# A small language-model layer on one core: its tiles placed anew in on-chip memory, and its rank projection done with four matmuls in place of six

## The chip, the cores and the metric

One Trainium2 chip, of which the program uses one core. The metric is the device time of one execution in microseconds; three runs of the kernel before gave 281.59, 281.72 and 282.27, so its median is 281.72.

## The reference, cut to what matters

A layer over 16 sequences of 128 tokens, 256 wide: a token embedding with a rank-16 correction, a gated linear attention block, and a feed-forward block with 8 experts; each block takes a layer-normed input and is added to the residual.

```python
h = base_weight.T[x] + lora_A[x] @ lora_B                     # rank 16
n = layernorm(h)
q, k, v, g = n @ Wq, n @ Wk, n @ Wv, n @ Wg                   # 256, 256, 512, 512 columns
gk = log_sigmoid(n @ gk_w1 @ gk_w2 + gk_b2) / 16              # rank 16 between the two
b  = cumsum(gk, within a chunk of 64)
o  = causal linear attention of q*exp(b), k*exp(-b), v        # 4 heads, chunk 64, state carried on
h  = h + (rmsnorm(o) * g_norm * silu(g)) @ Wo
e  = position // 16                                           # 8 experts, 16 positions each
h  = h + (silu(layernorm(h) @ w1[e]) * (layernorm(h) @ w3[e])) @ w2[e]
```

## The kernel before, in words

**Two-part products.** The matrices are float32. Each operand of a product is split into a high part (a copy in the rounded matmul format, `_hi`) and a low part (what is left, `_lo`), and `split_mm` (lines 1031 to 1038) forms hi·hi, hi·lo and lo·hi, which are the lines 1035, 1036 and 1037 of every profile row. ScalarE makes the high part (`copy`, line 502), VectorE or GpSimd the low part by a subtraction.

**The stages.** The sequences go in 8 pairs. An opening (lines 1146 to 1165) gathers the embeddings of pair 0. Then `step(i)` runs for i = 0 to 7, on every engine, in an order written out by hand; while step i does the projections of pair i (`fw`), it does the attention values, norm and transposes of pair i-1 (`bk`), the output projection, residual and second norm of pair i-2 (`cc`), and the embedding of pair i+1 (`en`). A closing (lines 1271 to 1296) ends the last pairs, and the expert stage follows: for each of 8 experts, six chunks of `up` (gate and up product) and `down` (product with w2, two chunks behind). Steps 2 to 6 have all four parts.

**TensorE's order in a full step** (lines 1167 to 1265): transposes of the normed `xn` (line 1175); output projection of half 0 of pair i-2 (12 matmuls of 256 columns), `scores`, output projection of half 1 (12); two transposes of the gathered rank columns (line 1202); the rank projection `x @ gk_w1` into `lr_ps[:, 1, :]` (6 matmuls, lines 1213 and 1214); q and k (24 matmuls of 256 columns, weights `wa_*`, streamed `x_*`); `lora` (line 1185, reads `lr_x` and `lr_w`); `values` half 0 (line 1088); `xt2` (line 1076); `gates` (line 1129, reads `lr_x`, `lr_w`, gives z); `output_gate` half 0 (6 matmuls of 512 columns, here `x_*` are the loaded weights and `wa_*` is streamed); `values` half 1; `v_proj` half 0 (6 of 512 columns); the cumulative sum (line 1253); `o_transpose` half 0 (line 1117); `v_proj` half 1 and `output_gate` half 1 (12 of 512); `o_transpose` half 1.

**What hangs on what in a step.** `lr_ps` (16 partitions, two halves of 256 columns: the embedding's rank columns and the rank projection) is copied by ScalarE into `lr_x[0:16]`, copied again into `lr_x[64:80]`, and VectorE writes the low part to `lr_x[32:48]` (line 883); the other rows hold 1.0, one of them carrying the bias. `lora` and `gates` contract over the 81 rows so filled (`LK`). VectorE then adds `lora` to the gathered rows (`Hres`, line 892), and takes statistics; GpSimd forms the inverse deviations (`rstd`, line 451, then `rr` for the heads, line 439); VectorE makes `gk` (line 793) and the gated heads `og` (line 775); `og` goes to `o_transpose`. On ScalarE the high part of the transposed heads, two exponentials of the cumulative sum, a table load (line 505) and `silu` half 0 (line 534) follow `o_transpose` half 0; the next step's output projection waits for that `silu` (line 1064).

```python
            def split_mm(out, w_pairs, x_pairs):
                n = len(w_pairs)
                for k, ((wh, wl), (xh, xl)) in enumerate(zip(w_pairs, x_pairs)):
                    mm(out, wh, xh, start=k == 0, stop=False)
                    mm(out, wh, xl, start=False, stop=False)
                    last = mm(out, wl, xh, start=False, stop=k == n - 1)
```

**Where tiles lie.** Tiles are placed in the order of their `sb(...)` lines (79 to 135), each at a multiple of 32 bytes. From that order and the sizes, the byte at which a partition's part begins, by its rest modulo 128, is: `ident`, `mask`, `cum_w` 0; `wa_hi`, `wa_lo`, `wo_*`, `raw*`, `e_*` 64; `G`, `Hres`, `xn`, `x_*`, `lr_x`, `v_sb`, `sg`, `qg`, `kg`, `am` 32; `og`, `o_*`, `xn2`, `x2_*` 0. A row of `wa_*` has 1552 columns, 6208 bytes, which is 48.5 times 128; its first 16 columns are the rank weights. So the q, k, g and v columns begin at 0 for the first half of the contraction and at 64 for the second, beside `x_*` at 32.

**Opening.** VectorE sets the constants (lines 699 to 705), clamps the token ids (708 to 712), and later takes `lr_w`'s low part, `wa_lo` of the q and k columns (722) and `lr_x`'s low part (820). GpSimd makes `ident`, `mask` and `cum_w` and issues the two first gathers (401). ScalarE copies `lr_w`, then `wa_hi` of the rank, q and k columns (512, 514), then `lr_x`.

Of the kernel before, what the change touches and what calls it, by code (L numbers as in the profile page):

```python
# [17 lines left out]
B, S, D = 16, 128, 256  # L18
# [6 lines left out]
P = 128  # L25
# [17 lines left out]
LK = 2 * BLK + RANK + 1  # L43
# [21 lines left out]
def layer_kernel(nc, ids, table, w_attn, w_o, low_rank, g_norm, w13, w2,  # L65
# [5 lines left out]
    with ctx:  # L71
# [9 lines left out]
        cum_w = sb("cum_w", [P, P])
        minus_half = sb("minus_half", [P, 8])

        lr_w = sb("lr_w", [3 * BLK, 2, D], f32r)
        gn_sb = sb("gn_sb", [P, 1])
        wa_hi = sb("wa_hi", [P, KT, WCOLS], f32r)
        wa_lo = sb("wa_lo", [P, KT, WCOLS], f32r)
        wo_hi = sb("wo_hi", [P, H, D], f32r)  # L90
# [9 lines left out]
        G = sb("G", [P, 2, TW])  # L100
        Hres = sb("Hres", [P, B, D])
# [22 lines left out]
        am = sb("am", [P, 2, 2, 2, P])
        sq = sb("sq", [P, NV])
# [16 lines left out]
        lr_raw = sq[0:3 * BLK, :].rearrange("p (a n) -> p a n", a=2)  # L142
# [3 lines left out]
        def lr_in_bank(b):  # L146
            return b[0:RANK, :].rearrange("p (a n) -> p a n", a=2)
# [20 lines left out]
        wa_hi_done, wa_lo_done, ones_done = sem("wa_hi_done"), sem("wa_lo_done"), sem("ones_done")  # L168
        wa_g_lo_done = sem("wa_g_lo_done")
# [858 lines left out]
        def _(pe):  # L1028
# [138 lines left out]
            def step(i):  # L1167
# [27 lines left out]
                def rank_transposes():  # L1195
# [199 lines left out]
```

## Time and profile before

| | us |
|---|---|
| median of 3 runs | 281.72 |
| profiled execution, its own time | 282.63 |
| its span, first to last instruction | 279.8 |
| TensorE matmul busy | 266.5 (95%) |
| weight loads busy | 242.6 (87%) |
| VectorE, ScalarE, GpSimd busy | 217.1, 180.2, 116.4 |

The profiled execution is one run; what lies between its span and its own time (2.8 us) is around the first and last instruction. PE is TensorE's matmuls, PEld its weight loads, DVE VectorE, ACT ScalarE, POOL GpSimd, SP the engine that issues most DMAs. Matmuls are pipelined, so their busy times overlap; the distance from one start to the next (the pitch) tells how fast a row of them goes.

### The profile page before, as it was taken

Reading aid. Unit: us, or ns where it says so; the run is one execution under the profiler, and the core shown is the slowest. Engines: PE = TensorE matmul, PEld = TensorE weight load, DVE = VectorE, ACT = ScalarE, POOL = GpSimd, SP = SyncE. Lnnn points to the kernel's source line nnn. Section 1 sums busy time; section 2 is a strip of 40 time slices with the busy share of each in tenths; the row PEclk is TensorE's granted clock in tenths of the full one; section 3 lists DMA queues with packets and bytes.
Section 4 is the critical chain, followed back from the end, with each engine's and each line's share of the span. In section 5 each row is a group of like instructions: output and inputs, shape, how many; then the busy total and the mean of one; then the engine's idle time right before and its main releaser. Section 6 shows DMA issues by size and latency. Waiting matters only on the chain.

```text
span 279.8 us, 6207 instructions
## 1 busy us (share of the span) xinstructions
PE 266.5 (95%) x2012; PEld 242.6 (87%) x2012; DVE 217.1 (78%) x455; ACT 180.2 (64%) x360; POOL 116.4 (42%) x144
## 2 busy tenths in 40 slices
PE   6687999999999999999999899999999999999994
PEld 6566798988979889889899789999999999999993
DVE  3634857787797878887975877598999999899852
ACT  4472767575874884767759542477777777777631
POOL 5333134145253461351602233365566566566400
PEclk9997999999999999999999999999999999999999
DMA  4673552102103011021000002933849476550210
GB/s 125 176 272 159 137 225 33 46 2 41 40 1 62 15 25 52 0 40 37 0 10 30 0 6 86 378 117 106 287 153 312 178 246 190 203 189 0 75 39 37
DMA packets 11490, 28.89 MB, mean 103 GB/s; under 512 B 1392, under 2 KB 6000, under 8 KB 11472
## 3 DMA queue, kind: packets, MB, share of 16 engines
q1 hardware_dynamic: 10704, 26.44, 27.4%
q0 software_dynamic: 768, 2.23, 4.6%
q8 instruction: 9, 0.15, 0.2%
q14 instruction: 9, 0.07, 0.1%
HBM read 24.47 MB, written 4.19 MB: 102 GB/s over the span
## 4 chain that ended last, share of the span: by engine, by line
PE 82%; issue 7%; DVE 5%; ACT 3%; POOL 1%; DMA 1%; DVEq 0%; POOLq 0%
PE bank L1035 19%; PE bank L1037 17%; PE bank L1036 17%; PE bank L1326 5%; PE bank L1325 5%; PE bank L1088 4%; PE bank L1328 3%; PE bank L1141 3%; PE bank L1117 3%; PE bank L1253 2%; DMA og<-table,ids_ok 1%; PE bank L1175 1%; PE bank L1076 1%; DVE og L775 1%; ACT x_hi L502 1%
## 5 line engine op out<-in xcount | busy, mean ns | idle before, releaser
L491 POOL TENSOR_TENSOR e_lo<-raw,e_hi 128x512 fp32r<-128x512 f32 (+1 forms) x42 | 54.1, 1293 | 35.6 <-ACT e_hi L502 35.4
L1035 PE MATMUL bank<-x_hi,e_hi 128*128 (+1 forms) x176 | 49.9, 283 | 0.4 <-DVE x_lo L976 0.4
L1037 PE MATMUL bank<-x_hi,e_lo 128*128 (+1 forms) x176 | 48.9, 278 | 0.0
L1036 PE MATMUL bank<-x_lo,e_hi 128*128 (+1 forms) x176 | 48.9, 278 | 0.0
L502 ACT ACTIVATE e_hi<-raw 128x512 fp32r<-128x512 f32 (+2 forms) x96 | 46.9, 495 | 0.1
L1013 DVE TENSOR_TENSOR o_lo<-og,o_hi 128x256 fp32r<-128x256 f32 x40 | 33.8, 845 | 5.6 <-ACT o_hi L502 4.6
L1035 PEld LDWEIGHTS bank<-x_hi,e_hi 128*128 128x128 f32 x176 | 33.1, 188 | 1.5 <-DVE x_lo L976 0.6
L1036 PEld LDWEIGHTS bank<-x_lo,e_hi 128*128 128x128 f32 x176 | 33.1, 188 | 0.0
L1037 PEld LDWEIGHTS bank<-x_hi,e_lo 128*128 128x128 f32 x176 | 33.1, 188 | 0.0
L502 ACT ACTIVATE o_hi<-og 128x256 fp32r<-128x256 f32 (+1 forms) x48 | 20.1, 419 | 19.0 <-DVE og L1005 18.8
L984 DVE TENSOR_TENSOR e_lo<-raw,e_hi 128x256 fp32r<-128x256 f32 (+1 forms) x42 | 29.5, 703 | 0.0
L1326 PE MATMUL bank<-e_lo,o_hi 128*128 128x256 f32 (+1 forms) x96 | 28.5, 297 | 0.0
L1325 PE MATMUL bank<-e_hi,o_hi 128*128 128x256 f32 x96 | 28.0, 291 | 0.4 <-DVE o_hi L1013 0.4
L1035 PE MATMUL bank<-wa_hi,x_hi 128*128 128x512 f32 x64 | 27.2, 425 | 0.9 <-DVE Hres L892 0.9
L1037 PE MATMUL bank<-wa_hi,x_lo 128*128 128x512 f32 x64 | 25.8, 404 | 0.0
L1036 PE MATMUL bank<-wa_lo,x_hi 128*128 128x512 f32 x64 | 25.7, 402 | 0.0
L678 ACT ACTIVATE am<-bank 128x256 f32<-128x256 f32 (+1 forms) x48 | 18.0, 375 | 11.8 <-PE bank L1037 11.6
L1005 DVE TENSOR_TENSOR og<-am,bank 128x256 f32<-128x256 f32 (+1 forms) x48 | 19.9, 415 | 7.2 <-ACT am L678 6.4
L1035 PE MATMUL bank<-x_hi,wa_hi 128*128 128x256 f32 (+1 forms) x80 | 22.8, 285 | 0.4 <-DVE x_lo L858 0.3
L1037 PE MATMUL bank<-x_hi,wa_lo 128*128 128x256 f32 (+1 forms) x80 | 22.6, 283 | 0.0
L1036 PE MATMUL bank<-x_lo,wa_hi 128*128 128x256 f32 (+1 forms) x80 | 22.4, 280 | 0.0
L1328 PE MATMUL bank<-e_hi,o_lo 128*128 128x256 f32 x80 | 22.3, 279 | 0.0
(122 smaller groups left out, 688.4 us busy)
## 6 DMA issues: line engine op xcount, KB each, us to landing
raw<-w SPq DMA_DIRECT2D x16, 768.0 KB, 5.1
raw<-w SPq DMA_DIRECT2D x8, 640.0 KB, 5.3
scratch<-Hres SPq DMA_DIRECT2D x8, 256.0 KB, 2.1
sg<-scratch SPq DMA_DIRECT2D x8, 256.0 KB, 3.9
out<-v_sb SPq DMA_DIRECT2D x8, 256.0 KB, 2.7
raw<-w_attn SPq DMA_DIRECT2D x2, 512.0 KB, 5.4
raw<-w_attn SPq DMA_DIRECT2D x1, 528.0 KB, 3.8
raw<-w_o SPq DMA_DIRECT2D x1, 512.0 KB, 4.0
```

The source lines that it names most:

```text
L491: nc.gpsimd.tensor_tensor(e_lo[:, a:a + n], raw[1 - s][:, a:a + n], e_hi[:, a:a + n].bitcast(f32), ALU.subtract).then_inc(w13_lo_done, 1)
L502: return nc.scalar.activation(dst, src, ACT.Copy)
L678: nc.scalar.activation(s_act[0:r, w:w + ET], gu_ps[c % 3][0:r, 0:ET], ACT.Silu).then_inc(act_done, 1)
L984: nc.vector.tensor_tensor(e_lo[0:r, a:a + n], raw[1 - s][0:r, a:a + n], e_hi[0:r, a:a + n].bitcast(f32), ALU.subtract).then_inc(w2_lo_done, 1)
L1005: nc.vector.tensor_tensor(h32[0:r, w:w + ET], s_act[0:r, w:w + ET], up, ALU.mult).then_inc(mul_done, 1)
L1013: nc.vector.tensor_tensor(low, h32[0:r, w:w + ET], h_hi[0:r, w:w + ET].bitcast(f32), ALU.subtract).then_inc(hlo_done, 1)
L1035: mm(out, wh, xh, start=k == 0, stop=False)
L1036: mm(out, wh, xl, start=False, stop=False)
L1037: last = mm(out, wl, xh, start=False, stop=k == n - 1)
L1325: mm(y, h_hi[:, h], e_hi[:, a:a + D], start=c == 0, stop=False)
L1326: last = mm(y, h_hi[0:r, h], e_lo[0:r, a:a + D], start=False, stop=c == FC - 1)
L1328: last = mm(y, h_lo[:, h], e_hi[:, a:a + D], start=False, stop=False)
```

## The change

Tiles are made in another order. By it, and by the sizes, `ident`, `mask`, `cum_w`, `x_*`, `x2_*`, `o_*`, `lr_x`, `kg`, `am`, `xn`, `xn2`, `og`, `Hres`, `G`, `sg` begin at 0 modulo 128; `wa_*`, `wo_*`, `e_*`, `raw*`, `lr_w`, `wr`, `qg`, `v_sb` at 64. The rank weights leave `wa_*`, whose rows become 1536 columns (6144 bytes, 48 times 128). For `x2_*`, `o_*`, `e_*` and `wo_*` the two rests are those of before.

The rank weights get a tile `wr` of 48 columns: the high part in columns 0 to 15, zeros, the low part in 32 to 47. One matmul of `wr` with `x_hi` and one with `x_lo`, for each half of the contraction, give four matmuls in place of six; the result has 48 partitions, of which 0 to 15 hold the high weights' product and 32 to 47 the low weights'. `lr_x` and `lr_w` grow from 96 to 128 partitions, so that `gates` adds both by contracting over 113 rows in place of 81. ScalarE's copy of `lr_ps` becomes two copies where a step has both halves (16 partitions and 48 partitions, 256 columns each). In the opening VectorE sets `lr_x` in two memsets and `wr` in one, ScalarE copies `wr`'s high part behind `wa_hi`, and VectorE subtracts its low part before `wa_lo`.

```diff
-LK = 2 * BLK + RANK + 1
+RW = BLK + RANK
+LK = 3 * BLK + RANK + 1
...
+        x_hi = sb("x_hi", [P, KT, PT], f32r)
...
+        half_line = sb("half_line", [P, 16])
+        wa_hi = sb("wa_hi", [P, KT, WCOLS - RANK], f32r)
+        wa_lo = sb("wa_lo", [P, KT, WCOLS - RANK], f32r)
...
+        lr_w = sb("lr_w", [4 * BLK, 2, D], f32r)
+        wr = sb("wr", [P, KT, RW], f32r)
...
-            copy(wa_hi[:, :, 0:WQK], wa_raw[:, :, 0:WQK]).then_inc(wa_hi_done, 1)
+            copy(wa_hi[:, :, 0:WQK - RANK], wa_raw[:, :, RANK:WQK]).then_inc(wa_hi_done, 1)
+            act.wait_ge(pads_done, 1)
+            copy(wr[:, :, 0:RANK], wa_raw[:, :, 0:RANK]).then_inc(wr_done, 1)
...
-                    copy(lr_x[0:RANK, parts, :], lr_ps[:, parts, :]).then_inc(lrx_hi_done, 1)
+                    if parts.start == 0:
+                        last = copy(lr_x[0:RANK, 0, :], lr_ps[0:RANK, 0, :])
+                    if parts.stop == 2:
+                        last = copy(lr_x[0:RW, 1, :], lr_ps[:, 1, :])
+                    last.then_inc(lrx_hi_done, 1)
...
-            nc.vector.memset(lr_x[:, :, :].bitcast(f32), 1.0).then_inc(ones_done, 1)
+            nc.vector.memset(lr_x[0:2 * BLK, :, :].bitcast(f32), 0.0).then_inc(ones_done, 1)
+            nc.vector.memset(lr_x[2 * BLK:, :, :].bitcast(f32), 1.0).then_inc(ones_done, 1)
+            nc.vector.memset(wr[:, :, :].bitcast(f32), 0.0).then_inc(pads_done, 1)
...
+            dve.wait_ge(wr_done, 1)
+            nc.vector.tensor_tensor(wr[:, :, BLK:RW], wa_raw[:, :, 0:RANK], wr[:, :, 0:RANK].bitcast(f32),
+                                    ALU.subtract).then_inc(wr_done, 1)
...
-                    split_mm(lr_ps[:, 1, :], weights(0, RANK), tokens(0, PT)).then_inc(
-                        opening["rank"] if opened(j) else lrx_done, 1)
+                    if opened(j):
+                        pe.wait_ge(wr_done, 2)
+                    for k in range(KT):
+                        mm(lr_ps[:, 1, :], wr[:, k, :], x_hi[:, k, :], start=k == 0, stop=False)
+                        last = mm(lr_ps[:, 1, :], wr[:, k, :], x_lo[:, k, :], start=False, stop=k == KT - 1)
+                    last.then_inc(opening["rank"] if opened(j) else lrx_done, 1)
```

## Rows read from the trace of the kernel before

**Rows 1.** The page: the chain that ended last, by engine.
```profile
PE 82%; issue 7%; DVE 5%; ACT 3%; POOL 1%; DMA 1%; DVEq 0%; POOLq 0%
```

**Rows 2.** Waits of weight loads, steps 2 to 6: total us, times, longest.
```profile
PEld bank L1253 <- DVE gk L793: 1.7, 5, 0.3
PEld bank L1117 <- DVE og L775: 1.2, 5, 0.2
```

**Rows 3.** Expert stage: us, PE, PEld, DVE, ACT, POOL, PEclk, DMA share, GB/s.
```profile
177.00:279.00 102.00, 99.07 (x797) 94.62 (x795) 85.92 (x154) 68.78 (x180) 54.08 (x42) 1.00 0.48 165
```

**Rows 4.** Timeline of step 6, all engines: start us, us, what [idle before <-releaser].
```profile
127.09 0.59 ACT L502 ACTIVATE lr_x<-bank 16x512 fp32r<-16x512 f32 x1 [3.44 <-PE bank L1037]
128.43 0.68 DVE L883 TENSOR_TENSOR lr_x<-bank,lr_x 16x512 fp32r<-16x512 f32 x1
129.62 0.73 DVE L743 TENSOR_SCALAR xn<-Hres,mv,rstd 128x256 f32 x2 [0.51 <-POOL rstd L431]
130.48 0.69 DVE L892 TENSOR_TENSOR Hres<-G,bank 128x512 f32 x1
134.07 1.01 POOL L439 TENSOR_TENSOR rr<-ms,minus_half 128x4 f32<-128x4 f32 x1
134.57 0.69 DVE L793 SCALAR_TENSOR_TENSOR gk<-bank,lsig 128x512 f32<-128x512 f32 x1 [0.32 <-ACT lsig L547]
135.18 1.12 DVE L775 SCALAR_TENSOR_TENSOR og<-bank,rr,sg 128x128 f32<-128x128 f32 x4
136.35 0.66 PE L1117 MATMUL bank<-ident,og 128*128 128x128 f32 x4
139.93 0.60 ACT L534 ACTIVATE sg<-bank 128x512 f32<-128x512 f32 x1
140.58 0.39 PE L1035 MATMUL bank<-wo_hi,o_hi 128*128 128x256 f32 x1
```

**Rows 5.** Timeline of TensorE alone, for pitches, in the same columns.
```profile
126.90 0.28 PE L1035 MATMUL bank<-x_hi,wa_hi 128*128 128x256 f32 x1
...
129.75 0.41 PE L1185 MATMUL bank<-lr_w,lr_x 81*128 81x256 f32 x2
...
266.31 0.28 PE L1036 MATMUL bank<-x_lo,e_hi 128*128 x1
...
267.61 0.28 PE L1325 MATMUL bank<-e_hi,o_hi 128*128 128x256 f32 x1
...
268.30 0.28 PE L1035 MATMUL bank<-x_hi,e_hi 128*128 x1
...
269.66 0.28 PE L1325 MATMUL bank<-e_hi,o_hi 128*128 128x256 f32 x1
```

**Rows 6.** Timeline of steps 0, 1 and 7, in the same columns.
```profile
21.68 0.47 PE L1185 MATMUL bank<-lr_w,lr_x 81*128 81x256 f32 x2 [1.65 <-DVE lr_x L883]
36.40 0.69 DVE L892 TENSOR_TENSOR Hres<-G,bank 128x512 f32<-128x512 f32 x1 [1.79 <-PE bank L1185]
148.74 0.60 ACT L543 ACTIVATE lsig<-bank 128x512 f32<-128x512 f32 x1 [0.23 <-PE bank L1129]
```

**Rows 7.** Timeline of the opening, in the same columns.
```profile
1.76 0.48 DVE L704 MEMSET lr_x<- 96x512 f32 x1
2.53 0.17 DVE L708 TENSOR_SCALAR ids_f<-ids_raw 128x16 f32<-128x16 int32 x1 [0.27 <-DMA ids_raw<-ids]
2.75 0.67 POOL L387 TENSOR_SCALAR_AFFINE_SELECT cum_w<-cum_w 64x128 f32<-64x128 f32 x2
2.94 0.17 DVE L712 TENSOR_SCALAR ids_ok<-ids_f 128x16 int32<-128x16 f32 x1
4.04 1.22 POOL L401 DMA_INDIRECT og<-table,ids_ok  x1 [0.61 <-POOL cum_w L387]
8.11 0.27 ACT L502 ACTIVATE lr_x<-bank 16x128 fp32r<-16x128 f32 x1 [1.34 <-PE bank L1149]
8.41 0.28 DVE L820 TENSOR_TENSOR lr_x<-bank,lr_x 16x128 fp32r<-16x128 f32 x1 [0.35 <-ACT lr_x L502]
```

More of the change, by code:

```diff
@@ L81, in layer_kernel @@
         cum_w = sb("cum_w", [P, P])
[L82 to L89, printed above, removed]
+        x_hi = sb("x_hi", [P, KT, PT], f32r)
+        x_lo = sb("x_lo", [P, KT, PT], f32r)
+        x2_hi = sb("x2_hi", [P, E * KT * ET], f32r)
+        x2_lo = sb("x2_lo", [P, E * KT * ET], f32r)
+        o_hi = sb("o_hi", [P, 2, H, P], f32r)
+        o_lo = sb("o_lo", [P, 2, H, P], f32r)
+        lr_x = sb("lr_x", [4 * BLK, 2, PT], f32r)
+        kg = sb("kg", [P, KT, PT])
+        am = sb("am", [P, 2, 2, 2, P])
+        xn = sb("xn", [P, 2, D])
+        xn2 = sb("xn2", [P, 2, D])
+        og = sb("og", [P, 2, NV])
+        sq = sb("sq", [P, NV])
+        lsig = sb("lsig", [P, 2 * D])
+        gk = sb("gk", [P, 2, D])
+        e_pos = sb("e_pos", [P, KT, PT])
+        e_neg = sb("e_neg", [P, KT, PT])
+        Hres = sb("Hres", [P, B, D])
+        G = sb("G", [P, 2, TW])
+        sg = sb("sg", [P, 2, NV])
+        half_line = sb("half_line", [P, 16])
+        wa_hi = sb("wa_hi", [P, KT, WCOLS - RANK], f32r)
+        wa_lo = sb("wa_lo", [P, KT, WCOLS - RANK], f32r)
         wo_hi = sb("wo_hi", [P, H, D], f32r)
         wo_lo = sb("wo_lo", [P, H, D], f32r)
-        raw = [sb(f"raw{s}", [P, RAW]) for s in range(2)]
         e_hi = sb("e_hi", [P, RAW], f32r)
         e_lo = sb("e_lo", [P, RAW], f32r)
+        raw = [sb(f"raw{s}", [P, RAW]) for s in range(2)]
+        lr_w = sb("lr_w", [4 * BLK, 2, D], f32r)
+        wr = sb("wr", [P, KT, RW], f32r)
+        qg = sb("qg", [P, KT, PT])
+        v_sb = sb("v_sb", [P, 2, NV])
+        minus_half = sb("minus_half", [P, 8])
+        gn_sb = sb("gn_sb", [P, 1])
         ids_raw = sb("ids_raw", [P, B], i32)
@@ L553, in _ @@
                 act.wait_ge(of(t, opening["lrx"], lrx_done), 1)
-                copy(lr_x[0:RANK, 0, cols], src[:, 0, cols]).then_inc(of(t, opening["lrx_hi"], lrx_hi_done), 1)
+                copy(lr_x[0:RANK, 0, cols], src[0:RANK, 0, cols]).then_inc(of(t, opening["lrx_hi"], lrx_hi_done), 1)
                 act.wait_ge(of(t, opening["lrx_hi"], lrx_hi_done), 1)
-                copy(lr_x[2 * BLK:2 * BLK + RANK, 0, cols], lr_x[0:RANK, 0, cols].bitcast(f32)).then_inc(
+                copy(lr_x[3 * BLK:3 * BLK + RANK, 0, cols], lr_x[0:RANK, 0, cols].bitcast(f32)).then_inc(
                     of(t, opening["lrx_dup"], lrx_dup_done), 1)
@@ L577, in step @@
                     act.wait_ge(wa_v_in, 16)
-                    copy(wa_hi[:, :, WQKG:], wa_raw[:, :, WQKG:]).then_inc(wa_hi_done, 1)
+                    copy(wa_hi[:, :, WQKG - RANK:], wa_raw[:, :, WQKG:]).then_inc(wa_hi_done, 1)
                     act.wait_ge(opening["rank"], 1)
-                    copy(lr_x[0:RANK, 1, :], lr_ps[:, 1, :]).then_inc(opening["rank_hi"], 1)
+                    copy(lr_x[0:RW, 1, :], lr_ps[:, 1, :]).then_inc(opening["rank_hi"], 1)
                     act.wait_ge(opening["rank_hi"], 1)
-                    copy(lr_x[2 * BLK:2 * BLK + RANK, 1, :], lr_x[0:RANK, 1, :].bitcast(f32)).then_inc(opening["rank_dup"], 1)
+                    copy(lr_x[3 * BLK:3 * BLK + RANK, 1, :], lr_x[0:RANK, 1, :].bitcast(f32)).then_inc(opening["rank_dup"], 1)
                     act.wait_ge(wa_g_in, 16)
-                    copy(wa_hi[:, :, WQK:WQKG], wa_raw[:, :, WQK:WQKG]).then_inc(wa_hi_done, 1)
+                    copy(wa_hi[:, :, WQK - RANK:WQKG - RANK], wa_raw[:, :, WQK:WQKG]).then_inc(wa_hi_done, 1)
                     log_sigmoid(0)
```

64 lines of the change are left out of this document (22 added, 42 removed).

## The prediction, written before the result was known

> **What bounds the kernel now.** I read the page first, then the waits, then the timelines. By the chain that ended last, 82% of the span is TensorE's matmuls [rows 1]: it looks as if each nanosecond saved on TensorE came off the end. The waits of the weight loads say otherwise for the steps: in steps 2 to 6 each step's cumulative sum waited for VectorE's `gk` (1.7 us over 5) and its transposes for `og` (1.2 us over 5) [rows 2]. The matmul rows hide that, since a matmul still runs while the next weight load waits.
>
> The timeline of step 6 [rows 4] shows a second chain beside TensorE's, without slack. VectorE ends `xn` (line 743) at 129.62 + 0.73 = 130.35; `lora` starts at 129.75 and takes 0.41 [rows 5], to 130.16, and its landing lets `Hres` start at 130.48. From there statistics and GpSimd's powers follow until `rr` ends at 134.07 + 1.01 = 135.08; `og` starts at 135.18 and ends at 136.30; TensorE transposes it at 136.35, 0.05 later. Behind that, on ScalarE, come copy, exponentials, table load and `silu`, which ends at 139.93 + 0.60 = 140.53; the next step's output projection starts at 140.58, again 0.05 later. So a full step is VectorE, GpSimd and ScalarE from `Hres` to the output projection, and TensorE alone only from there to the residual. What TensorE saves in between is kept only as far as it brings `Hres` forward. The expert stage is the other way round: 99.07 of 102.00 us are matmuls, VectorE has 16 us to spare [rows 3].
>
> **The change part by part.**
>
> *Rank.* Two of six matmuls go in each of 8 steps. They stream the same 256 columns as those of q and k behind them, of which 24 start from 126.90 to 129.75 [rows 5]: 2.85/24 = 0.119 us each, so 0.24 us a step. The weights become 48 columns wide; those of q and k have 128 at the same pitch, so it costs nothing. `lora` and `gates` contract over 113 rows, not 81: both lie under the 128 rows of the matmuls around, so none.
>
> *Placement, q and k.* Their 118.8 ns are at streamed tile and weights 32 bytes apart. The expert stage already has the 64 bytes that q and k get: there 11 starts from 266.31 to 267.61 are 118.2 ns apart, and 12 from 268.30 to 269.66 113.3 [rows 5]. The same placement gives both, so 64 bytes apart permits the short pitch and does not ensure it. Bounds: 0.6 and 5.5 ns each; I take the middle, 3 ns, 24 x 3 = 0.07 us a step. So rank and q/k bring `lora` and `gates` forward by 0.31 us (0.25 to 0.37).
>
> A rule of the Trainium skill speaks against this part. "TensorE: Matmul & The Clock Gate", in "Step-by-step: what each phase is for", has two independent read ports, one for the streamed operand and one for the weights, so that loading the next weights takes nothing from the running matmul. By it the placement would give nothing, and the sum would be the first rival's. The two pitches of one placement in the trace leave this open.
>
> *Placement, 512 columns.* Here the streamed and the loaded tile change places. Bounds from the same two pitches: nothing, and twice 5.5 = 11 ns on each of 24 a step. They lie inside the other engines' chain (from `Hres` to `og`, and from the transposes to `silu`), so they count nothing; were that cover gone, 24 x 11 = 0.26 us a step.
>
> *What reaches the end, steps 2 to 6.* With `lora` 0.31 us earlier, VectorE is late next: it ends `xn` at 130.35. Its instructions start up to 0.08 before the one ahead ends (`og` at 135.18, `gk`'s end at 134.57 + 0.69 = 135.26), so `Hres` moves from 130.48 to between 130.27 and 130.35, by 0.13 to 0.21; I take 0.17. Nothing earlier on that chain moves: the residual and norm ahead of `xn` hang on the output projection. `lora` itself also waits for `lr_x`'s low part, which ends at 128.43 + 0.68 = 129.11, 0.33 before 129.44; it covers the move just so. The rest of the chain keeps its length, so 5 x 0.17 = 0.85 us.
>
> *Steps 0, 1, 7.* Here TensorE is waited for. In step 1 VectorE idles 1.79 us before `Hres`, for `lora`; in step 7 ScalarE idles 0.23 for `gates`; in step 0 `lora` waits for `lr_x`, which stands behind the log-sigmoid, that is, behind `gates` [rows 6]. All 0.31 go through (if in step 7 nothing else on ScalarE stands ahead; its table load follows the same copies, which move along): 3 x 0.31 = 0.93. The closing's waits go from engine to engine; 0 to 0.1, I take 0.
>
> *ScalarE's second copy.* The copy of 512 columns takes 0.59; one of 128 takes 0.27 [rows 4, 7], so one of 256 about 0.38, and two in a pipeline about 0.68: 0.1 more a step. They start 0.24 earlier, and VectorE reads the result only at 128.43, 0.75 after the present end of the copy. Hidden; without that cover 6 x 0.1 = 0.6. The gathers and the stores on GpSimd's and SP's queues wait for the same `Hres` and residual as before.
>
> *Opening.* VectorE's memset of `lr_x` takes 0.48 whatever its partitions, so twice: 0.44 more by their starts, and `wr`'s (96 columns against 512) about 0.1. VectorE now waits 0.27 for the ids ahead of 2.53, which takes up as much of it, so `ids_ok` ends not at 2.94 + 0.17 = 3.11 but at about 3.4. GpSimd's last mask ends at 2.75 + 0.67 = 3.42, and the gather starts at 4.04 [rows 7]: hidden by a hair; bounds 0 and 0.3. `wr`'s copy falls into ScalarE's 1.34 idle us, its subtraction (at most the 0.28 of line 820's) into VectorE's 0.35 [rows 7]. The wait that it adds on VectorE has `wa_lo` and line 820 behind it, and the same 0.35 cover both. I take 0.
>
> *Expert stage.* The rests of its four tiles stay, and so should its pitch: 0.
>
> *Sum:* 0.85 + 0.93 = 1.78 us less. The profiled execution took 282.63 for its span of 279.8: 280.85. It stands 0.91 above the median of 281.72; from the median, 279.94. The step's own ends: 3 x 0.25 + 5 x 0.13 - 0.3 = 1.1 and 3 x 0.37 + 5 x 0.21 + 0.1 = 2.3, so 279.4 to 280.6.
>
> **Rivals.**
>
> *The placement does nothing.* Pitches stay at 118.8; rank alone moves `lora` by 0.24. Steps 2 to 6 still give 0.85, the others 0.71: 1.56, so 280.2. For it: the unequal pitches of one placement. Against: the short pitch never appears in the q/k rows. The skill's rule on the two ports, above, would give this time.
>
> *Hidden almost wholly.* If in steps 2 to 6 `Hres` is held by VectorE's own order, and not by `lora`, those 0.85 vanish; with the opening's 0.1 to 0.3 on the path, 0.6 to 0.8 remain: 281.0. For it: only 0.13 us lie between `xn`'s end and `Hres`. Against: other instructions there follow without such a gap.
>
> *TensorE sets the end everywhere,* as the chain of waits has it. Then 16 x 0.118 = 1.9, q/k 192 x 5.5 ns = 1.1, and half of 11 ns for the 192 long ones, 1.1: 4.1, so 277.6. Against: the waits for `gk` and `og`.
>
> *Slower: the expert stage loses its short pitch.* Its place is the 797 matmuls after 177 us [rows 3], where nothing covers TensorE. Its tiles keep their rest by 128, but `e_hi` and `e_lo` lie elsewhere by larger powers of two. If the half at 113.3 goes to 118.2, that is 400 x 4.9 ns = 2.0 us, 281.9; if all go as far above the long pitch again, at 123, 797 x 7.3 = 5.8, 285.7. It decides from 4.5 ns on 400 matmuls. For it: the pitch has two levels for a reason that no row shows. Against: the relations by which the change is made are the same there.
>
> **How the numbers follow.** Forecast 0.43, placement without effect 0.24, hidden 0.19, TensorE everywhere 0.05, expert stage 0.09. Predicted time 279.9, its own range 279.4 to 280.6. For 8 in 10 I take 278.6 to 281.5: it holds the first three and leaves out the last two and a little of the third. What this measurement can tell from no change is about 0.3%, 0.85 us, so faster means below 280.87 and slower above 282.57. Faster: nearly all of the forecast and of the first rival, the third, a little of the hidden one: 0.69. Slower: most of the expert rival, 0.07. The rest, 0.24, the same.
>
> **What would show it.** In a full step: four rank matmuls; q/k pitch near 116 (or 113 or 118); `Hres` straight behind `xn`; `og`'s transposes still waiting for VectorE, now longer; the output projection still 0.05 behind `silu`; steps 2 to 6 shorter by about 0.17 each, step 1 by 0.3. In the opening the gather still at about 4.04. In the expert stage the two pitches in the same groups. The prediction is wrong if a full step shrinks by 0.3 or not at all, if the expert stage changes by over 0.5 us, or if the gather comes late.

## The result, and the profile after

The changed kernel took 280.27 us (median of 6 runs, 279.9 to 281.22); the kernel before, beside it, 281.94 (281.59 to 282.62). The ratio is 0.9944, 95% interval 0.9924 to 0.9965. 279.9 was forecast, so the time came out as predicted. Its terms did not: the opening was taken at nothing and cost up to 0.8 us, steps 2 to 6 gained 1.34 us where 0.85 was summed, and the errors nearly cancelled.

The table has the kernels of this study. "Steps 2 to 6" is the distance from the second to the seventh start of `Hres`, "first" the start of the first; these and the stage are of one profiled execution each, in us. Each ratio is to runs of the kernel before that were taken beside that kernel, so it is not a quotient of two medians of this table. The profiled execution of the changed kernel was the slowest of its 6 runs (281.22), that of its repeat e_after the fastest of 12 (279.5).

| kernel | median | ratio to before, 95% | first | steps 2 to 6 | expert stage |
|---|---|---|---|---|---|
| before | 281.94 | | 22.19 | 94.08 | 99.74 |
| changed | 280.27 | 0.9944 [0.9924, 0.9965] | 23.00 | 92.74 | 99.77 |
| changed, again (e_after) | 280.23 | 0.995 [0.9931, 0.9968] | 22.15 | 92.77 | 99.74 |
| e_open | 279.72 | 0.9935 [0.9905, 0.9965] | 22.04 | 92.75 | 99.78 |
| e_rank6 | 281.33 | 0.9988 [0.9965, 1.0012] | 22.98 | 93.49 | 99.75 |
| e_qk16 | 279.38 | 0.9898 [0.9864, 0.9932] | 22.75 | 92.77 | 99.74 |
| e_dve | 281.41 | 0.9995 [0.9977, 1.0013] | 22.25 | 94.01 | 99.78 |
| e_zero | 284.9 | 1.0135 [1.0103, 1.0167] | 22.45 | 93.70 | 102.44 |
| e_192 | 279.58 | 0.9919 [0.9893, 0.9945] | 22.17 | 93.15 | 99.94 |
| e_ffn | 279.08 | 0.9914 [0.9886, 0.9943] | 21.75 | 93.00 | 99.32 |
| e_ffn_warm | 280.76 | 0.9962 [0.9941, 0.9983] | 21.62 | 93.10 | 99.26 |
| e_ffn256 | 281.03 | 0.9976 [0.9956, 0.9997] | 21.72 | 92.81 | 100.94 |
| e_flip | 278.35 | 0.9865 [0.9841, 0.9888] | 21.86 | 92.93 | 98.19 |
| e_full | 275.0 | 0.9734 [0.9707, 0.976] | 21.96 | 92.95 | 95.27 |

The page of the changed kernel, the clock by slices of 7 us and the chain that ended last:

```profile
PEclk9996899999999999999999999999999999999999
PE 80%; issue 6%; DVE 5%; DMA 3%; ACT 3%; POOL 1%; DVEq 0%; POOLq 0%; SPq 0%
```

By the chain, TensorE still looks like the bound [rows 1]. The clock is at half (1.2 GHz) for 6.8 us from 23.2 us on, behind a stretch in which TensorE had waited 1.66 us for `lr_x`; in the kernel before that was 3.4 us from 23.1 on, and in the second profiled execution of the changed kernel it did not happen, though TensorE waited 1.66 us there too. From the first to the second `Hres` it took 14.68, 14.21 and 13.55 us in these three. So that stretch differs by up to 1.1 us between executions, and it is longest where the clock was at half longest. Whether the change has a part in it is not shown: the mean granted clock was 0.989 and 0.991 in the two sets of runs of the changed kernel, and 0.992 to 0.994 in the sets of the kernel before that were taken beside the variants.

Waits of the weight loads in steps 2 to 6 (total us, times, longest), and the timeline of step 6:

```profile
PEld bank L1130 <- DVE og L788: 2.0, 9, 0.2
PEld bank L1270 <- DVE gk L806: 1.6, 5, 0.3
```
```profile
126.79 0.28 PE L1048 MATMUL bank<-x_hi,wa_hi 128*128 128x256 f32 x1
...
129.40 0.28 PE L1050 MATMUL bank<-x_hi,wa_lo 128*128 128x256 f32 x1
129.51 0.40 PE L1198 MATMUL bank<-lr_w,lr_x 113*128 113x256 f32 x2
129.75 0.73 DVE L756 TENSOR_SCALAR xn<-Hres,mv,rstd 128x256 f32 x2 [0.51 <-POOL rstd L432]
130.41 0.68 DVE L905 TENSOR_TENSOR Hres<-G,bank 128x512 f32 x1
133.98 1.01 POOL L440 TENSOR_TENSOR rr<-ms,minus_half 128x4 f32<-128x4 f32 x1
134.32 0.69 DVE L806 SCALAR_TENSOR_TENSOR gk<-bank,lsig 128x512 f32<-128x512 f32 x1
135.02 1.13 DVE L788 SCALAR_TENSOR_TENSOR og<-bank,rr,sg 128x128 f32<-128x128 f32 x4
136.20 0.66 PE L1130 MATMUL bank<-ident,og 128*128 128x128 f32 x4
139.78 0.60 ACT L537 ACTIVATE sg<-bank 128x512 f32<-128x512 f32 x1
140.43 0.39 PE L1048 MATMUL bank<-wo_hi,o_hi 128*128 128x256 f32 x1
```

The 24 of q and k go from 126.79 to 129.51: 113.3 ns each, where they had 118.8 [rows 5]. `lora` now starts ahead of `xn`, and `Hres` 0.66 behind `xn`'s start where it was 0.86 [rows 4]: it starts 0.07 before `xn` ends, in VectorE's own order, and no longer waits for TensorE. Something else moved too: `gk` shows no wait for ScalarE any more (0.32 before) and starts 3.91 behind `Hres` in place of 4.09, so `og` starts 0.03 behind the end of `rr` where it was 0.10. From `Hres` to `og` it is 4.61 us in place of 4.70. Over the five periods, `Hres` closer behind `xn` gave about 0.97 us of the 1.34, and the shorter way from `Hres` to `og` about 0.40; 0.23 of that came in step 2, where `gk` had waited 0.66. Behind `og` nothing changed: 4.75 us to `sg` before, 4.76 after. The transposes wait more often for `og` (9 times, 5 before), as they should if TensorE runs ahead.

The opening:

```profile
1.76 0.48 DVE L711 MEMSET lr_x<- 64x512 f32 x1
2.41 0.48 DVE L712 MEMSET lr_x<- 64x512 f32 x1 [0.16 <-issue]
2.97 0.14 DVE L713 MEMSET wr<- 128x96 f32 x1
3.04 0.17 DVE L717 TENSOR_SCALAR ids_f<-ids_raw 128x16 f32<-128x16 int32 x1
3.46 0.17 DVE L721 TENSOR_SCALAR ids_ok<-ids_f 128x16 int32<-128x16 f32 x1
4.55 1.22 POOL L402 DMA_INDIRECT og<-table,ids_ok  x1 [1.16 <-DVE ids_ok L721]
7.03 1.22 DVE L732 TENSOR_TENSOR wa_lo<-raw,wa_hi 128x1024 fp32r<-128x1024 f32 x1
7.06 1.23 POOL L410 COPY ids_now<-ids_ok 128x2 int32<-128x2 int32 x1
9.11 0.98 POOL L415 DMA_INDIRECT G<-table,ids_now  x1 [0.81 <-POOL ids_now L410]
15.82 1.06 ACT L503 ACTIVATE wa_hi<-raw 128x1024 fp32r<-128x1024 f32 x1 [1.39 <-DMA raw<-w_attn]
23.00 0.69 DVE L905 TENSOR_TENSOR Hres<-G,bank 128x512 f32<-128x512 f32 x1 [0.66 <-PE bank L1198]
```

The gather is 0.51 late against [rows 7], and `Hres` 0.81. In the expert stage 92 us hold as many matmuls as before. The views are the windows from 176.5 to 268.5 us of before and of after (us, PE, PEld, DVE, ACT, POOL, PEclk, DMA share, GB/s):

```profile
176.50:268.50 92.00, 92.00 (x744) 88.34 (x745) 81.08 (x142) 65.97 (x173) 54.08 (x42) 1.00 0.52 180
```
```profile
176.50:268.50 92.00, 92.00 (x745) 88.34 (x745) 81.42 (x143) 66.42 (x174) 54.27 (x42) 1.00 0.52 177
```

Between the two profiled executions the start of the expert stage moved by 0.59 us, from 176.35 to 175.76: +0.81 to the first `Hres`, +0.46 to the second, -1.34 over steps 2 to 6, -0.51 from the seventh `Hres` on.

### The profile page after: what moved, and what is told of

The parts are those of the page before. It is cut to its first block, busy times and chain, and to the rows that moved or that the text cites. A ratio compares the mean times of both kernels' runs of the same rounds, so it can differ in the third digit from the quotient of the medians.

```text
span 279.2 us, 6185 instructions
## 1 busy us (share of the span) xinstructions
PE 265.6 (95%) x1996; PEld 241.9 (87%) x1996; DVE 217.8 (78%) x458; ACT 180.6 (65%) x367; POOL 117.2 (42%) x144
## 4 chain that ended last, share of the span: by engine, by line
PE 80%; issue 6%; DVE 5%; DMA 3%; ACT 3%; POOL 1%; DVEq 0%; POOLq 0%; SPq 0%
PE bank L1048 18%; PE bank L1049 16%; PE bank L1050 16%; PE bank L1343 5%; PE bank L1342 5%; PE bank L1101 4%; PE bank L1345 3%; PE bank L1130 3%; PE bank L1154 3%; PE bank L1270 2%; DMA raw<-w_attn 2%; DMA og<-table,ids_ok 1%; PE bank L1188 1%; DVE og L788 1%; PE bank L1089 1%
## 5 line engine op out<-in xcount | busy, mean ns | idle before, releaser
L1026 DVE TENSOR_TENSOR o_lo<-og,o_hi 128x256 fp32r<-128x256 f32 x40 | 34.7, 867 | 5.8 <-ACT o_hi L503 4.9
L1048 PE MATMUL bank<-wa_hi,x_hi 128*128 128x512 f32 x64 | 27.9, 435 | 0.9 <-DVE Hres L905 0.9
L997 DVE TENSOR_TENSOR e_lo<-raw,e_hi 128x256 fp32r<-128x256 f32 (+1 forms) x42 | 28.4, 677 | 0.0
L503 ACT ACTIVATE lr_x<-bank 48x256 fp32r<-48x256 f32 (+2 forms) x17 | 5.4, 353 | 22.9 <-PE bank L1230 20.4
L1343 PEld LDWEIGHTS bank<-e_lo,o_hi 128*128 128x128 f32 (+1 forms) x96 | 18.0, 187 | 2.1
```

The source lines that it names most:

```text
L503: return nc.scalar.activation(dst, src, ACT.Copy)
L997: nc.vector.tensor_tensor(e_lo[0:r, a:a + n], raw[1 - s][0:r, a:a + n], e_hi[0:r, a:a + n].bitcast(f32), ALU.subtract).then_inc(w2_lo_done, 1)
L1026: nc.vector.tensor_tensor(low, h32[0:r, w:w + ET], h_hi[0:r, w:w + ET].bitcast(f32), ALU.subtract).then_inc(hlo_done, 1)
L1343: last = mm(y, h_hi[0:r, h], e_lo[0:r, a:a + D], start=False, stop=c == FC - 1)
```

## The experiments

**The opening: ids first (e_open), and the changed kernel again (e_after).**

```diff
-            nc.vector.memset(lr_x[2 * BLK:, :, :].bitcast(f32), 1.0).then_inc(ones_done, 1)
-            nc.vector.memset(wr[:, :, :].bitcast(f32), 0.0).then_inc(pads_done, 1)
-            nc.vector.memset(eps_sb[:, :], EPS).then_inc(eps_set, 1)
             dve.wait_ge(ids_in, 16)
...
+            nc.vector.memset(lr_x[2 * BLK:, :, :].bitcast(f32), 1.0).then_inc(ones_done, 1)
+            nc.vector.memset(wr[:, :, :].bitcast(f32), 0.0).then_inc(pads_done, 1)
+            nc.vector.memset(eps_sb[:, :], EPS).then_inc(eps_set, 1)
```

> The changed kernel with one difference: VectorE does the three operations on the token ids ahead of the second lr_x memset, the wr memset and the eps_sb memset. Theory (the added memsets delay the ids, these the first gather by 0.51 us, and that delay grows to 0.81 us by the first residual addition): ids_ok starts at 2.94 us again instead of 3.46, the first gather issues at about 4.04 instead of 4.55, the first Hres starts at about 22.2 instead of 23.0, and the kernel takes 279.3 to 279.8 us where the changed kernel took 280.27. Rival 1 (only the 0.51 us comes back, the rest is the wait for the second part of w_attn, which has another cause): Hres at 22.5, 279.8 us. Rival 2 (the opening is off the path that sets the end, since later steps absorb it): the time stays at 280.2 to 280.3 us.

> The changed kernel as it is, once more, beside its variants and on the same chip as they are. Every theory expects 280.0 to 280.5 us, the first Hres at 22.9 to 23.1 us and an expert stage of 99.8 us. It gives the kernel that the two others are read against.

The timeline of e_open's opening:

```profile
3.10 0.17 DVE L718 TENSOR_SCALAR ids_ok<-ids_f 128x16 int32<-128x16 f32 x1
4.19 1.22 POOL L402 DMA_INDIRECT og<-table,ids_ok  x1 [0.76 <-POOL cum_w L388]
6.71 0.18 POOL L410 COPY ids_now<-ids_ok 128x2 int32<-128x2 int32 x1
7.70 1.51 POOL L415 DMA_INDIRECT G<-table,ids_now  x1 [0.81 <-POOL ids_now L410]
```

In before, after and here, the gather starts 1.10, 1.09 and 1.09 us behind the start of `ids_ok`. So the ids were on the path before the change too, and the `cum_w` that the profile names as releaser here and in [rows 7] was not: its mask ended at about 3.4 in all three. That is the first 0.5 us; e_open got 0.36 of it back, since one added memset still stands ahead of the ids (`ids_ok` at 3.10, not at the 2.94 that was expected). The second part: with the gathers later, GpSimd's small copy `ids_now` meets VectorE's `wa_lo` and takes 1.23 us in place of 0.18, and the second pair of gathers goes out 1.4 later. The Trainium skill, "SBUF — State Buffer", section "SBUF: two separate sides", says that VectorE and GpSimd share a pair of ports that one holds for a whole instruction; the copy that ends with `wa_lo` (8.29 and 8.25) agrees. The copy took that long in all six kernels with the memsets in front (1.12 to 1.23 us, `wa_lo` starting 0.03 to 0.14 ahead of the copy), and in none of the eight others (0.18). These gathers then run beside the load of `w_attn` that `wa_hi` waits for; that they delay it is argued and not shown, and in two of the six kernels `wa_hi` did not wait at all.

How late that load lands differs between executions: with the changed opening `wa_hi` started at 15.82, 15.81, 14.99, 15.57, 14.13 and 14.11 us in six kernels, and `Hres` at 23.00, 22.98, 22.45, 22.75, 22.15 and 22.25, mean 22.60; in the seven kernels with the ids first `Hres` came at 21.62 to 22.17, mean 21.87. These means mix kernels measured on several chips. Among kernels measured together, the memsets in front cost 0.4 to 0.9 us (three against e_open), 0.4 and 0.5 (e_after against e_ffn and e_ffn_warm) and 0.1 (e_dve against e_192); against the one trace of the kernel before (22.19) they cost 0.81 in the first execution of the changed kernel and nothing in the second. So the theory of the full 0.8 holds for the first execution only. The end moved less surely: 280.23 and 280.27 with the memsets in front, 279.72 with the ids there, and the intervals overlap, so the rival by which later steps absorb it is not excluded.

**Rank alone undone (e_rank6).**

```diff
-                        mm(lr_ps[:, 1, :], wr[:, k, :], x_hi[:, k, :], start=k == 0, stop=False)
-                        last = mm(lr_ps[:, 1, :], wr[:, k, :], x_lo[:, k, :], start=False, stop=k == KT - 1)
+                        rank, wh, wl = lr_ps[0:RANK, 1, :], wr[:, k, 0:RANK], wr[:, k, BLK:RW]
+                        mm(rank, wh, x_hi[:, k, :], start=k == 0, stop=False)
+                        mm(rank, wh, x_lo[:, k, :], start=False, stop=False)
+                        last = mm(rank, wl, x_hi[:, k, :], start=False, stop=k == KT - 1)
```

> The changed kernel, placement and opening kept, with the rank product of six matmuls of 16 columns again in place of four of 48. Theory (in steps 2 to 6 VectorE, ScalarE and GpSimd set the pace from one Hres to the next, and TensorE's lead of rank -0.24 and q/k -0.12 us a step is worth more than the 0.21 us that Hres could move): TensorE comes 0.24 us later, of which 0.15 was surplus, so steps 2 to 6 get 0.09 us longer each (0.45), steps 0, 1 and 7 0.24 each (0.72): 281.4 us. Rival (rank does not pay: what the steps gained came from the placement alone): 280.3 us, Hres periods of steps 2 to 6 stay at 18.55 to 18.66 us. Rival (TensorE sets the end everywhere): 8 x 0.24, 282.2 us.

281.33 us: 1.1 of the 1.5 to 1.7 us are gone again, as the theory had it to 0.1 us; but steps 2 to 6 are 0.75 longer (0.45 expected), so the terms behind that sum were not as expected. Placement without rank keeps 0.59 of the 1.34 in the steps; at the end its 0.9988 of the kernel before cannot be told from no change. Waits of VectorE from 60 to 128 us (total us, times, longest), of after and of e_rank6:

```profile
DVE gk L806 <- ACT lsig L550: 0.4, 1, 0.4
```
```profile
DVE gk L806 <- ACT lsig L550: 1.6, 4, 0.6
```

TensorE's lead reaches the chain by two doors: `lora` to `Hres`, and `gates` over ScalarE's log-sigmoid to `gk`.

**What sets the pace of a full step (e_qk16, e_dve).** e_qk16 leaves out the products of q and k with `x_lo`; e_dve adds work to VectorE.

```diff
-                        last = split_mm(q_ps[:, m * PT:(m + 1) * PT], weights(COL_Q + m * P, P), tokens(0, PT))
+                        last = hi_mm(q_ps[:, m * PT:(m + 1) * PT], weights(COL_Q + m * P, P), tokens(0, PT))
```
```diff
+                    nc.vector.memset(idle[:, :], 0.0)
                     need(dve, mv_done, j)
```

> The changed kernel without the 8 matmuls of q and k per step that multiply by x_lo (16 of 24 are left, the products with the low part of x are missing in q and k): 8 x 113.4 ns = 0.91 us less on TensorE in each of 8 steps. Theory (in steps 2 to 6 Hres already starts straight behind xn, and the chain of VectorE, ScalarE and GpSimd from one Hres to the next sets the pace): steps 2 to 6 gain 0 to 0.1 us each, steps 0, 1 and 7 the 0.9 each: about 277.5 us, Hres periods of steps 2 to 6 at 18.5 to 18.66. Rival (TensorE still bounds a full step): 0.9 in each step, 273.0 us, periods of 17.7.

> The changed kernel with one VectorE memset of an unused 128x512 tile added right behind each residual addition Hres in the steps (the 64x512 memsets of the opening took 0.48 us, with a distance of 0.56 to the next instruction). Nothing waits for its tile. Theory (the chain of VectorE, GpSimd and ScalarE from one Hres to the next sets the pace of steps 2 to 6): the Hres periods of steps 2 to 6 grow by 0.45 to 0.6 us each, from 18.6 to 19.1, and the kernel by 2.5 to 4 us, to 282.7 to 284.2. Rival (TensorE or ScalarE sets the pace and VectorE has room): periods grow by under 0.15, the kernel by under 1 us.

0.91 us less of TensorE in each step left steps 2 to 6 where they were, 92.77 against 92.74 and 92.77: TensorE does not bound them any more. The rest of that expectation fell: step 7 gained 0.04 to 0.14 in place of 0.9 (45.31 us from the last `Hres` to the experts, 45.35 and 45.45 in the changed kernel). The time fell by 0.9, not by 2.8; it is the median of 4 runs that lie 2.5 us apart. The timeline of e_dve:

```profile
111.44 0.68 DVE L906 TENSOR_TENSOR Hres<-G,bank 128x512 f32 x1
112.18 0.48 DVE L908 MEMSET idle<- 128x512 f32 x1
112.58 0.69 DVE L746 BATCH_NORM_STATS2 stats<-Hres 128x6 f32 x2
116.33 1.13 DVE L789 SCALAR_TENSOR_TENSOR og<-bank,rr,sg 128x128 f32<-128x128 f32 x4 [0.18 <-POOL rr L441]
```

The memset takes 0.48, the statistics start 1.14 us behind `Hres` in place of 0.81, and `og` 4.89 in place of 4.64: 0.25 a step arrives, about half of what I expected and above what the rival allows. The kernel took 1.1 to 1.2 us more, where 2.5 to 4 were expected. VectorE is part of the pace; of the 0.48, 0.15 fell into its wait ahead of the statistics and 0.08 into room behind them.

**Does the distance matter at all (e_zero)?** Distance is the difference of the bytes at which two tiles begin in a partition, modulo 128 ("by 128") or modulo 256 ("by 256").

```diff
-        half_line = sb("half_line", [P, 16])
+        half_line = sb("half_line", [P, 32])
```

> The changed kernel with half_line 32 floats wide instead of 16, so that what TensorE streams and what it loads beside it stand 0 instead of 64 bytes apart by 128; weight rows and rank as in the changed kernel. Theory (the 64 bytes make the short q/k pitch): q/k goes from 114.4 ns back to about 118 ns in steps 2 to 6, rank from 114 to 118; that is 0.13 us of TensorE a step, within the surplus of 0.15, so the time stays within 0.4 us of the changed kernel's: 280.3 to 280.7 us. The expert stage stays at a mean of 116 ns. Rival 1 (the distance does not matter, the rows' multiple of 128 or the four matmuls give the short pitch): q/k stays at 113 to 114 ns and the time at 280.3. Rival 2 (the distance matters to every stream): the expert stage goes to 118 ns throughout, 322 fast pitches x 4.7 ns = 1.5 us more, 281.8 us.

Its timeline, 22 pitches of q and k, and its window of the expert stage:

```profile
126.38 0.28 PE L1048 MATMUL bank<-x_hi,wa_hi 128*128 128x256 f32 x1
...
129.02 0.28 PE L1049 MATMUL bank<-x_lo,wa_hi 128*128 128x256 f32 x1
```
```profile
176.50:268.50 92.00, 92.00 (x725) 88.38 (x724) 81.95 (x140) 65.97 (x172) 54.81 (x42) 1.00 0.53 178
```

Nearly all pitches of 256 columns became 120 ns, in q and k, the output projection and the expert stage, where not one of 758 was below 116. The kernel is 4.6 us slower than the changed one and slower than before. My theory had q and k right in sign and the expert stage wrong, and the steps did not hide it: steps 2 to 6 took 0.96 us more. The rival that had every stream depend on the distance is right, at 120 ns in place of its 118. The 512-column ones went the other way, from 233 to between 230 and 231. The rule on two independent read ports that the prediction weighed (the Trainium skill, "TensorE: Matmul & The Clock Gate", "Step-by-step: what each phase is for") doesn't agree with this: only addresses changed, and each 256-column matmul took 2 to 7 ns longer. The measurement decides.

**What chooses between 113.3 and 117.8 (e_192, e_ffn, e_ffn_warm, e_ffn256).** In the expert stage after the change (and before) the level changes exactly at the borders from up to down (at all 38 where TensorE did not wait), and stays in between; behind each expert's last down, where four matmuls take up to 314 ns, it begins at 118. At a border between the two, the tile loaded stands 0 apart from the tile that streams, for one matmul. In the timeline of the changed kernel, an up and then two downs begin: 12 pitches of 118, 18 near 114.

```profile
180.91 0.28 PE L1048 MATMUL bank<-x_hi,e_hi 128*128 128x256 f32 x1
...
182.32 0.28 PE L1342 MATMUL bank<-e_hi,o_hi 128*128 128x256 f32 x1
...
184.38 0.28 PE L1342 MATMUL bank<-e_hi,o_hi 128*128 128x256 f32 x1
```

```diff
+W2O = W13 + 16
+RAW = W2O + FC * D + 16
...
+        pad_o = sb("pad_o", [P, 16])
         o_hi = sb("o_hi", [P, 2, H, P], f32r)
...
+        pad_wo = sb("pad_wo", [P, 16])
         wo_hi = sb("wo_hi", [P, H, D], f32r)
```

(e_192: `half_line` of 48. e_ffn_warm: `keep_warm(12)` ahead of the stage. e_ffn256: `pad_o` and `pad_wo` of 48, `RAW` 32 larger.)

> The changed kernel with the ids operations ahead of the memsets, and half_line 48 floats wide: what streams and what is loaded stay 64 bytes apart by 128, but 192 (or 64) bytes in place of 64 (or 192) by 256, for the attention weights, the output weights and the expert weights at once. Theory A (only the distance by 128 counts): nothing changes, 512-column pitches of 233 ns, expert stage 99.75 us, time 279.5 to 279.9 us. Theory B (the distance by 256 counts too, as the kernel with o_hi moved by 64 and all weights behind it by 128 had 230.5 ns): the 512-column pitches go to 230.5 ns (24 a step x 2.6 ns = 0.06 us a step of TensorE, which steps 2 to 6 hide), q and k stay at 113 to 114.5, the expert stage's pitches no longer alternate between the two levels at each border, between 98.9 and 101 us for the stage, time 278.9 to 281 us.

> The changed kernel with the ids operations ahead of the memsets, and the expert stage placed anew: the w2 part of e_hi, e_lo and raw starts 64 bytes off the w13 part (0 by 128), o_hi and o_lo (which hold the gated hidden rows there) stand at 64 by 128 and wo_hi and wo_lo at 0, so that also at the borders between up and down what streams and what is loaded beside it are 64 bytes apart; in the changed kernel they are 0 apart for one matmul at each border. Theory A (the pitch of 113 or 118 ns is a state that a matmul with 0 apart can flip, and the border from up to down flips it each time): no flips any more, the whole expert stage stays at one of the two: 97.7 us at 113.4 (277.4 us in all) or 101.3 at 118 (281.1), where the changed kernel has 99.8; after the idle time in front of it, it begins at 118, so 118 is the likelier. Theory B (the flips at the border come from the change of the streamed shape or bank, whatever the placement): the pitches alternate as before, stage 99.8, 279.5 us. Rival (distance by 128 does not decide in the expert stage at all): the same 99.8 with other places of the flips.

> As e_ffn, and five more warm-up matmuls (12 in place of 7) in the wait of 0.69 us in front of the expert stage, so that its first matmul comes less than 0.15 us behind another one. Theory A1 (the state at the start is set by the idle time before, as rank and q/k begin at 118 ns behind an idle TensorE in steps 0 and 1 and mostly at 113 ns where they come straight behind transposes): the expert stage begins and, without flips, stays at 113.4 ns: 97.7 us, 277.4 us in all. Theory A2 (the start is 118 whatever comes before): 101.3 us, 281.1 us. Theory B (flips at each border as before): 99.8 us, 279.5 us. The five matmuls themselves end before x2_lo does and cost nothing.

> As e_ffn (ids ahead of the memsets, w2 at 0, o_hi and o_lo at 64, w13 at 64 by 128), with pads such that in the whole expert stage, at its borders too, what is loaded stands 192 by 256 behind what streams, for the high and the low parts alike; in e_ffn that was 192 in up and 64 in down, and e_lo stood at the other half of 256 than e_hi. The attention weights and the output weights stand to x and o as in the changed kernel by 256. Theory A (192 by 256 gives the short pitch, as up had it in e_ffn from the third up on): the whole stage at 113.4 ns, 97.7 us, time 277.4 us; 512-column pitches at 233 ns again. Theory B (which level a stream runs at is not set by the distance at all, only that it is not 120 ns): the two levels mix again, stage 99.2 to 99.9 us, time 279.0 to 279.7 us.

e_192 and e_ffn: the distance by 256 counts too. The 512-column pitches fell to between 230 and 231, as theory B of e_192 had it. But, against that theory, its expert stage went on alternating, and at the other border: a down, an up and the next down of its timeline begin with 6 pitches of 113 and 12 of 118 between them.

```profile
180.74 0.28 PE L1342 MATMUL bank<-e_hi,o_hi 128*128 128x256 f32 x1
...
181.42 0.28 PE L1048 MATMUL bank<-x_hi,e_hi 128*128 128x256 f32 x1
...
182.84 0.28 PE L1342 MATMUL bank<-e_hi,o_hi 128*128 128x256 f32 x1
```

Of the borders without a wait, all 38 from down to up flip the level there and none of the 38 from up to down, the reverse of the changed kernel, though by the order and sizes of the tiles the borders themselves are 0 apart by 256 in both. What differs is the distance around them: counted by 256 from the tile that streams to the one that is loaded, it goes from 192 in up to 64 in down in the changed kernel, and from 64 to 192 in e_192. In both, the level flips where the border leads from 192 to 64 (e_open and e_dve, placed as the changed kernel, miss it at one of 38). That is a pattern, and no cause of it is shown.

The stage of e_ffn stayed mixed, other than either of its theories said (up mostly 113.4, down 114 to 119). Moreover e_ffn had put `e_lo` at another rest by 256 than `e_hi`, so it decides nothing. e_ffn_warm began without a gap and still with 114 to 124 ns: theory A1 fell. Its median is 1.7 us above that of e_ffn, where its five matmuls were expected to cost nothing; the spans differ by 0.5 us in the median, and the rest stays unexplained. e_ffn256 is the clean form, with every pair and every border alike: all 758 pitches at 117.8, no flip, stage 100.94. Theory A of e_ffn (no 0 apart, no flip) holds there; theory A of e_ffn256 (this distance gives 113) fell.

**One flip per expert (e_flip).**

```diff
-            return (W2O + c * D, D)
+            return (W2O + c * D if c else W13, D)
+
+        def hcol(c):
+            return c % 3 * ET if c else 3 * ET + 16
```

> As e_ffn256, where every matmul of the expert stage ran at 117.8 ns and no border flipped the level; now exactly one border per expert has 0 apart again: the first chunk's w2 columns and its gated hidden rows are moved by 64 bytes (h to 0, w2 to 64 by 128; within this down they stay 64 apart), so that the border from up 2 to down 0 loads 0 apart from what streams; the border from down 0 to up 3 is 0 apart too, which in the changed kernel did not flip. Theory A (a border 0 apart from up to down flips the level, the level then stays until the stall at the last chunk of an expert, behind which TensorE begins at 118): up 2 of each expert at 118, everything from down 0 to the stall at 113.4: some 650 of 758 pitches short, 650 x 4.4 ns = 2.8 us less than the 100.94 of e_ffn256, stage 98.1, time 278.2 us. Theory B (the level is not set by the borders): 100.9 us as in e_ffn256, or a mixture at 99 to 100 that does not begin at down 0; time 279.5 to 281 us.

The timeline from the last down of an expert into the next chunk, and the window of the stage:

```profile
188.25 0.28 PE L1354 MATMUL bank<-e_hi,o_hi 128*128 128x256 f32 x1
188.46 0.38 PE L1355 MATMUL bank<-e_lo,o_hi 64*128 64x256 f32 x1
188.77 0.38 PE L1354 MATMUL bank<-e_hi,o_hi 128*128 128x256 f32 x1
189.08 0.38 PE L1355 MATMUL bank<-e_lo,o_hi 64*128 64x256 f32 x1
189.39 0.39 PE L1060 MATMUL bank<-x_hi,e_hi 128*128 128x256 f32 x1
189.62 0.28 PE L1061 MATMUL bank<-x_lo,e_hi 128*128 128x256 f32 x1
...
190.91 0.28 PE L1354 MATMUL bank<-e_hi,o_hi 128*128 128x256 f32 x1
...
191.60 0.28 PE L1060 MATMUL bank<-x_hi,e_hi 128*128 128x256 f32 x1
...
191.94 0.28 PE L1060 MATMUL bank<-x_hi,e_hi 128*128 128x256 f32 x1
```
```profile
176.50:268.50 92.00, 92.00 (x759) 88.39 (x758) 82.70 (x148) 66.20 (x176) 53.95 (x42) 1.00 0.51 173
```

From 189.62 to 190.91 eleven pitches of 117.3 ns; from 191.60 on 113, until the next stall. 626 of 757 are short, the stage takes 98.19 us (98.1 expected) and the kernel 278.35 (278.2 expected), faster than the changed kernel and than e_ffn256. The one flipping border leads from 192 to 64 by 256 here too, and the one behind it, from down 0 to up 3, from 64 to 192 and does not flip.

**Without the stall (e_full).**

```diff
-                    last = mm(y, h_hi[0:r, h], e_lo[0:r, a:a + D], start=False, stop=c == FC - 1)
+                    last = mm(y, h_hi[:, h], e_lo[:, a:a + D], start=False, stop=c == FC - 1)
```

> As e_flip, with two differences. The second product of each expert's last down uses all 128 rows, the 64 lower ones of its w2 low part being zeros, in place of 64 rows; in e_flip these four matmuls and the one behind them had pitches of 206, 313, 314, 309 and 224 ns, 0.79 us an expert above five of 115. And only expert 0 has the border 0 apart. Theory A (the switch between 128 and 64 rows makes the stall; the level of a pitch lasts as long as no stall and no border 0 apart comes): the pitches of these five become 113 to 118, TensorE needs up to 8 x 0.79 = 6.3 us less, and one flip in expert 0 keeps all later experts at 113.4 as far as TensorE runs without a gap; but VectorE was busy 11.16 us of each 12.0 there, so at most 0.8 us an expert can come: stage 92 to 96, time 272 to 276 us. Rival 1 (the stall is a wait of the last down for something else): pitches of 206 to 314 stay, and since the level falls back to 118 behind each of them with no later flip, the stage is 100.5, time 280.6 us. Rival 2 (VectorE becomes the bound almost at once): the stall goes, waits of TensorE take its place and bring the pitch back to 118: stage 97.5 to 98.5, time 277.5 to 278.5 us.

```profile
189.42 0.28 PE L1358 MATMUL bank<-e_hi,o_hi 128*128 128x256 f32 x1
189.53 0.28 PE L1359 MATMUL bank<-e_lo,o_hi 128*128 128x256 f32 x1
...
189.88 0.28 PE L1064 MATMUL bank<-x_hi,e_hi 128*128 128x256 f32 x1
```

The stall is gone, and past the end of the expert the pitch stays at 113, through a short wait (a pitch of 167 ns at 196.7), until a longer one of 311 ns at 198.7. From there on the level changes only where TensorE waited, up or down, and not at each wait; 329 are short, 449 long. VectorE, 93% busy there, now holds TensorE up at times. The stage is 95.27 us, inside the 92 to 96 expected, and the kernel takes 275.0, the best of the study.

## Why the prediction came out as it did

*Rank, 0.24 us a step: right* (0.78 us before, 0.54 after, in step 6). Undoing it alone cost 1.1 us of the end.

*Placement, q and k, 3 ns a pitch: the mechanism right, the size not one number.* 64 apart permits 113.3 and does not ensure it, as the prediction put it: 113.3 in six of eight steps after, 117.7 in two, and the other way round in e_ffn256, with 117.7 in seven of eight at the same distances. It is a level that a stage enters, not an average, and taking the middle described no step. The first rival (no effect) is out, by e_zero. The short level of q and k itself was worth little: steps 2 to 6 of e_ffn256 took 92.81 us against 92.74.

*512 columns: nothing gained, right* (233 before and after). With other distances, 0 apart among them, 230 to 231 was to be had.

*ScalarE's second copy: hidden, right:* `lora` starts straight behind q and k.

*Steps 2 to 6, 0.17 each: mis-sized.* They gained 1.34, 0.27 each. `Hres` moved 0.20 in step 6, inside the 0.13 to 0.21. The failed sentence is "the rest of the chain keeps its length": `gk` waited 0.32 for ScalarE in the row itself [rows 4], that wait hung on `gates`, and `gates` had moved. It gave 0.09 in step 6 and 0.40 over the five periods.

*Steps 0, 1, 7, 0.31 each: step 7 mis-sized, steps 0 and 1 not to be read.* From the seventh `Hres` on the two profiled executions gained 0.51 and 0.41. What steps 0 and 1 gave cannot be told from the opening and the clock: the second `Hres` came 1.27 later than before in one execution and 0.70 earlier in the other, where the sum has 0.62 earlier.

*Opening, "hidden by a hair", 0: wrong, and the step that failed.* It cost 0.8 in the profiled execution, and between 0.1 and 0.9 among kernels measured together. The prediction took the releaser that the profile named, GpSimd's mask, for the one that counted, and had the ids up to 0.3 late; they were 0.52 late (the memset's pair took 0.65 + 0.56, not 0.44 + 0.44) and had no cover at all. What followed, the copy behind `wa_lo` and, in some executions, the late weights, was not thought of.

*Expert stage, 0: right,* and the rival that made it slower had the right place and mechanism for a change that this one did not make: with 0 apart it cost 2.7 us.

That the sum came out is luck in part. From the second `Hres` to the experts the two executions gained 1.86 and 1.73 us, where 1.16 was summed. The medians gained 1.67 in all, so by difference about nothing is left for the opening and steps 0 and 1 together, where 0.62 was summed; how that divides between the memsets, the late weights and the clock stays open.

## What to carry to other kernels

A wait with two possible releasers is checked by distances: if the distance from one of them stays the same in several kernels while that from the other does not, the first is the real one, whatever the profile names. Where a chain of other engines sets the pace, look for every door by which the sped-up engine feeds it, each wait in the rows of the chain being one. Before reordering tiles for TensorE, read pitches one by one and not in the mean: two or three levels, with the places where they change, say what to move.

## What the runs showed of the hardware

- Float32 matmuls of 256 columns with a 128-row load beside each had a pitch of 120 ns with the streamed and the loaded tile 0 apart by 128 bytes, 113.3 or 117.8 with 64 apart, and 118.8 with 32 apart in the kernel before. With the high and the low parts placed alike by 256, the level in the expert stage held over up to 144 matmuls in a row (e_full). It changed at borders 0 apart or where TensorE had waited, and was 118 behind each stall at 64 rows. Of the borders 0 apart, only those that lead from 192 to 64 by 256 flipped it. Which level a row of q and k begins with stays open: seven of eight steps of e_ffn256 had 117.7 with the distances of the changed kernel.
- 512-column ones had 230 to 231 or 233 ns, by the distance by 256.
- Two products over 64 rows among products over 128 cost 0.79 us an expert, with their neighbours; zeros in the other 64 rows removed it.
- GpSimd's copy of two columns took 1.12 to 1.23 us in place of 0.18 where a VectorE subtraction had begun before it, in six kernels of six.
